# Attention with a spread schedule: heads normalised in pairs, and the output map and layer-norm statistics issued over 48 units

**Profiler page.** How to read it: one execution, slowest core, us unless ns; L and a number is a source line. 1 busy time by engine, 2 the same in 40 slices (tenths; PEclk the granted TensorE clock), 3 DMA queues, 4 the chain that set the end, 5 groups by cost and what they waited for, 6 DMA issues and landing times.

```text
span 1875.2 us, 22409 instructions; the slowest of 8 cores (1857.3 to 1875.2 us)
## 1 busy us (share of the span) xinstructions
PE 1691.6 (90%) x6768; PEld 1207.0 (64%) x6768; DVE 1203.3 (64%) x1342; ACT 994.9 (53%) x1469; POOL 2.5 (0%) x7
## 2 busy tenths in 40 slices
PE   6897999988988996369999999999999999999994
PEld 3674555644644654138777787776687777877772
DVE  2565799887888884335566656665565565566444
ACT  1565788687788772225445444455344454445441
POOL 0000000000000000000000000000000000000000
PEclk9898999998998997779999999999999999999997
DMA  7535300003003002332322333223152223223012
GB/s 220 134 102 156 100 12 9 7 9 96 10 10 96 10 6 96 100 131 74 110 71 88 111 91 104 92 91 112 57 158 88 93 85 106 92 93 115 24 40 90
DMA packets 73189, 153.91 MB, mean 82 GB/s; under 512 B 14680, under 2 KB 18792, under 8 KB 73072
## 3 DMA queue, kind: packets, MB, share of 16 engines
q1 hardware_dynamic: 68464, 144.09, 25.3%
q10 hardware_dynamic: 4608, 8.39, 1.3%
HBM read 127.16 MB, written 16.83 MB: 77 GB/s over the span
## 4 chain that ended last, share of the span: by engine, by line
PE 73%; DVE 9%; ACT 7%; issue 6%; DMA 3%; SPq 1%; DVEq 0%; ACTq 0%
PE psHa L707 12%; PE psHb L707 12%; PE psOa L725 9%; PE psOb L725 9%; PE psSb L564 3%; PE psUb L576 2%; PE psUb L577 2%; PE psSa L564 2%; PE psUa L576 2%; PE psUa L577 2%; PE psYa L622 1%; PE psHb L687 1%; PE psYb L626 1%; PE psHa L685 1%; ACT xr L1173 1%
## 5 line engine op out<-in xcount | busy, mean ns | idle before, releaser
L905 DVE SCALAR_TENSOR_TENSOR eB<-eA,xr 128x1024 fp32r<-128x1024 f32 x256 | 310.1, 1220 | 37.1 <-ACT eA L1177 20.8
L1212 ACT ACTIVATE w1A<-w1f 128x1024 fp32r<-128x1024 f32 x64 | 67.8, 1060 | 296.7 <-PE psHb L707 124.9
L725 PE MATMUL psOa<-hA,w2A 128*128 128x512 f32 x512 | 161.8, 397 | 24.9 <-DVE r L1009 21.7
L1173 ACT ACTIVATE xr<-psSa,Ub 128x1024 f32<-128x1024 f32 x128 | 144.1, 1126 | 70.3 <-PE psSa L564 63.7
L1225 ACT ACTIVATE hf<-evb,z1cols 128x128 f32<-128x128 f32 x500 | 158.4, 388 | 20.7 <-DVE hB L994 20.7
L725 PE MATMUL psOb<-hA,w2A 128*128 128x512 f32 x512 | 160.3, 394 | 0.4 <-DVE r L1009 0.4
L725 PE MATMUL psOa<-hB,w2B 128*128 128x512 f32 x512 | 158.9, 392 | 0.0
L707 PE MATMUL psHb<-zA,w1A 128*128 128x512 f32 x512 | 157.8, 389 | 0.2 <-issue 0.2
L1234 ACT ACTIVATE w2A<-w2f 128x512 fp32r<-128x512 f32 x128 | 80.5, 629 | 146.1 <-DVE w2f L975 51.4
L707 PE MATMUL psHa<-zA,w1A 128*128 128x512 f32 x512 | 157.9, 390 | 0.0
L725 PE MATMUL psOb<-hB,w2B 128*128 128x512 f32 x512 | 157.7, 389 | 0.0
(11 more groups left out here) (203 smaller groups left out, 2984.3 us busy)
## 6 DMA issues: line engine op xcount, KB each, us to landing
w1f<-w1p SPq DMA_DIRECT2D x64, 512.0 KB, 4.7
w2f<-w2p SPq DMA_DIRECT2D x128, 256.0 KB, 2.7
sqf<-z1d SPq DMA_DIRECT2D x20, 512.0 KB, 4.0
wqs<-wq SPq DMA_DIRECT2D x16, 512.0 KB, 8.2
xf<-xT SPq DMA_DIRECT2D x16, 512.0 KB, 5.0
wos<-woT SPq DMA_DIRECT2D x16, 512.0 KB, 4.5
xqb<-xT SPq DMA_DIRECT2D x32, 256.0 KB, 5.0
z1d<-xqb SPq DMA_DIRECT2D x32, 256.0 KB, 3.9
```

What stands on the lines that cost most here:

```text
L725: mm = e.matmul(psO[s][:, half * 512:(half + 1) * 512], w[:, ws], halves(hh, slot, half), start=(q == 0 and w is w2A), stop=(q == 3 and w ...
L905: e.scalar_tensor_tensor(eB[:, ss], eA[:, ss], -(CS - 1.0), xr[:, ss], op0=ALU.mult, op1=ALU.add).then_inc(v_eb)
L1173: e.activation(out=xr[:, ss], in_=psS[u % 2][:], func=AF.Exp, bias=Ub[:, col:col + 1], scale=1.0).then_inc(a_x)
```

**Starting point.**

| | before |
|---|---|
| time, median of 3 runs (lowest to highest) | 1870.95 us (1870.91 to 1876.46) |
| the profiled execution's own time / span of its slowest core | 1876.74 us / 1875.2 us |
| spans of the 8 cores | 1857.3 to 1875.2 us |
| busy share of the span: TensorE, VectorE, ScalarE | 90%, 64%, 53% |
| mean granted TensorE clock (share of full speed) | 0.960 to 0.968 |

**Reference program.**

```python
q = (x @ Wq.T).reshape(b, t, 8, 256)
kv_latent = x @ Wkv_down.T                       # rank 64
k = (kv_latent @ Wk_up.T).reshape(b, t, 8, 256)
v = (kv_latent @ Wv_up.T).reshape(b, t, 8, 256)
attn = softmax(einsum('bqhd,bkhd->bhqk', q, k) * 256 ** -0.5)
out = einsum('bhqk,bkhd->bqhd', attn, v).reshape(b, t, 2048)
x = layernorm(x + out @ Wo.T)
x = layernorm(x + ffn(x))     # 1024 -> 4096 -> 1024, gelu, a small token-dependent term in both weights
```

**Modification.** The side work is placed by tables over the units. The output map and the statistics of a block are 32 pieces at units 13 to 59 of the next block (one in about 1.5 units; in the last block 32 pieces in 37 units); the normalisation is 16 pieces in the first 12 units of the block after that (in the last block in units 53 to 62 of the same one). Every two heads are normalised as soon as both are done: their sums are moved to 128 partitions x 8, inverted there in one instruction, written to DRAM and read back spread over the partitions (`rb`); `spread_rc`, its four matmuls and the four long reciprocals are gone. The scaling and the split of `u` go by pairs as well, within the block. `b_map` is spread over units 3 to 58 of block 0. The list of who makes `eA` is computed from the side work of each unit. The loads of `xqb` and the stores of `z1` go by halves.

```diff
+def piece_slots(qi):
+    return [13 + i * (37 if qi == NQB - 1 else 48) // 32 for i in range(32)]
+def norm_slots(qi):
+    return [53 + k * 10 // 16 if qi == NQB - 1 else 64 + k * 12 // 16 for k in range(16)]
+PIECE, PIECE_AT, NORM = {}, {}, {}
+for _qi in range(1, NQB):
+    for _i, _r in enumerate(piece_slots(_qi)):
+        PIECE[64 * _qi + _r] = _i
+        PIECE_AT[_qi, _i] = 64 * _qi + _r
+    for _k, _r in enumerate(norm_slots(_qi)):
+        NORM.setdefault(64 * _qi + _r, []).append((_qi - 1, _k))
+SPLIT_AT = {}
+for _q in range(NQB - 1):
+    for _lc in range(4):
+        if _lc == 3:
+            SPLIT_AT[64 * _q + 75] = (_q, _lc)
+        elif _q == 0:
+            SPLIT_AT[64 + 3 + 2 * _lc] = (_q, _lc)
+        else:
+            SPLIT_AT[64 * _q + (38, 45, 59)[_lc]] = (_q, _lc)
+for _lc in range(3):
+    SPLIT_AT[64 * (NQB - 1) + (38, 45, 59)[_lc]] = (NQB - 1, _lc)
+BMAP = {3 + m * 57 // 32: m for m in range(32)}
+BTILE = {3 + (4 * i + 3) * 57 // 32 + 1: i for i in range(8)}
+WOLOAD = {3 + (2 * fc - fc % 4 - 4) * 57 // 32 + 1: fc for fc in range(4, 16)}
...
+def extra_work(u):
+    qi, r = divmod(u, 64)
+    act = vec = 0
+    if u >= 8 and r % 8 == 2:
+        act += 1
+    if u >= 16 and r % 16 == 9:
+        vec += 1
+    if u in SPLIT_AT:
+        act += 1
+        vec += 1
+    if qi == 0 and r in BTILE:
+        act += 1
+        vec += 1
+    vec += len(NORM.get(u, ()))
+    i = PIECE.get(u - 1)
+    if i is not None and i < 16 and i % 2 == 1:
+        vec += 1
+    i = PIECE.get(u + 2)
+    if i is not None and i >= 16 and i % 2 == 1:
+        act += 1
+    return act, vec
+def share_eA():
+    out, lead = [], 0.0
+    for u in range(NU):
+        act, vec = extra_work(u)
+        lead += (1.12 + 0.62 * act) - (1.22 + 0.68 * vec)
+        mine = lead + 1.12 / 2 <= 0.74 / 2 + 0.0
+        lead += 1.12 if mine else -0.74
+        lead = max(-1.6, min(1.6, lead))
+        out.append(mine)
+    return out
+EA_SHARE = share_eA()
 def scalar_makes_eA(u):
-    qi, r = divmod(u, 64)
-    if qi == 0:
-        return r % 5 in (1, 3)
-    return 4 <= r <= 13 or (16 <= r <= 30 and r % 2 == 0) or r == 48 or r >= 51
+    return EA_SHARE[u]
...
+    rsd = nc.dram_tensor("rsd", [4 * NQB, 1024], F32, kind="Internal").ap()
     ud = nc.dram_tensor("ud", [NTB, 4, TB], F32, kind="Internal").ap()
...
-    sums8 = sb(es_att, "sums8", [8, 512], F32, "right")
+    rsm = sb(es_att, "rsm", [128, 16], F32, "right")
+    rb = sb(es_att, "rb", [128, 2 * 512], F32, "right")
...
-        def load_xqb(qi):
-            ge(e, s_z1, 128 * qi)
-            if qi == 1:
+        def load_xqb(qi, half):
+            if qi > 0:
+                e.wait_ge(s_z1, 128 * (qi - 1) + (128 if qi == NQB - 1 else 64 * (half + 1)))
+            if qi == 1 and half == 0:
                 e.wait_ge(v_zc, 1)
-            for c in range(DC):
+            for c in range(4 * half, 4 * half + 4):
                 e.dma_start(out=xqb[:, c * 512:(c + 1) * 512],
-                            in_=xT[c * 128:(c + 1) * 128, qi * QBS:(qi + 1) * QBS]).then_inc(s_xq, 16)
-        def store_z1(qi, d0, d1):
-            for d in range(d0, d1):
+                            in_=xT[c * 128:(c + 1) * 128, qi * QBS:(qi + 1) * QBS]).then_inc(s_xq[half], 16)
+        def store_z1(qi, half):
+            for d in range(4 * half, 4 * half + 4):
                 e.wait_ge(v_n, 16 * qi + DC + d + 1)
                 e.dma_start(out=z1d[d * 128:(d + 1) * 128, qi * QBS:(qi + 1) * QBS],
                             in_=xqb[:, d * 512:(d + 1) * 512]).then_inc(s_z1, 16)
         def move_u(hq):
             qi, h = divmod(hq, H)
+            P_ = hq // 2
             us = ustage[:, (hq % 2) * 512:(hq % 2 + 1) * 512]
             e.wait_ge(a_us, hq + 1)
-            ge(e, v_us, 4 * qi)
+            ge(e, v_us, P_ - 3)
             e.dma_start(out=u_all[(h % 2) * 64:(h % 2) * 64 + 64, (h // 2) * 512:(h // 2 + 1) * 512],
                         in_=us[0:64, :]).then_inc(s_ua[hq % 2], 16)
-            e.dma_start(out=sums8[h:h + 1, :], in_=us[64:65, :]).then_inc(s_ua[hq % 2], 16)
+            ge(e, s_rd, 16 * (P_ - 1))
+            e.dma_start(out=rsm[(h % 2) * 64:(h % 2) * 64 + 64, (P_ % 2) * 8:(P_ % 2 + 1) * 8],
+                        in_=us[64:65, :].rearrange("o (p c) -> o p c", c=8)).then_inc(s_ua[hq % 2], 16)
+        def spread_r(P_):
+            e.wait_ge(v_rc, P_ + 1)
+            e.dma_start(out=rsd[P_].rearrange("(p c) -> p c", c=8),
+                        in_=rsm[:, (P_ % 2) * 8:(P_ % 2 + 1) * 8]).then_inc(s_rd, 16)
+            e.wait_ge(s_rd, 16 * (P_ + 1))
+            ge(e, v_un, P_ - 1)
+            for par in range(2):
+                e.dma_start(out=rb[64 * par:64 * par + 64, (P_ % 2) * 512:(P_ % 2 + 1) * 512],
+                            in_=bass.AP(tensor=rsd.tensor, offset=rsd.offset + P_ * 1024 + par * 512,
+                                        ap=[[0, 64], [1, 512]])).then_inc(s_rb[P_ % 2], 16)
         for fc in range(4):
             load_wo(fc)
@@ -345,18 +436,32 @@
         for fc in range(16):
             o = fc * 128 + 64 * ((fc // 2) % 2)
             e.dma_start(out=wvup[:, o:o + 64], in_=wvu[fc * 128:(fc + 1) * 128, :]).then_inc(s_wvu, 16)
-        load_xqb(0)
-        for fc in range(4, 16):
-            load_wo(fc)
-            if fc % 4 == 3:
-                move_u(fc // 4 - 1)
-        for hq in range(3, NQB * H):
-            qi, h = divmod(hq, H)
-            move_u(hq)
-            if qi > 0 and h == 7:
-                store_z1(qi - 1, 0, DC)
-                load_xqb(qi)
-        store_z1(NQB - 1, 0, DC)
+        load_xqb(0, 0)
+        load_xqb(0, 1)
+        for u in range(NU):
+            qi, r = divmod(u, 64)
+            if qi == 0 and r in WOLOAD:
+                load_wo(WOLOAD[r])
+            if u >= 8 and r % 8 == 3:
+                move_u(u // 8 - 1)
+            if u >= 16 and r % 16 == 6:
+                spread_r(u // 16 - 1)
+            if qi >= 2 and r == 9:
+                store_z1(qi - 2, 0)
+            if qi >= 2 and r == 12:
+                load_xqb(qi - 1, 0)
+                store_z1(qi - 2, 1)
+            if qi >= 2 and r == 14:
+                load_xqb(qi - 1, 1)
+            if qi == NQB - 1 and r == 61:
+                store_z1(NQB - 2, 0)
+                store_z1(NQB - 2, 1)
+        move_u(NQB * H - 1)
+        load_xqb(NQB - 1, 0)
+        load_xqb(NQB - 1, 1)
+        spread_r(4 * NQB - 1)
+        store_z1(NQB - 1, 0)
+        store_z1(NQB - 1, 1)
...
-        def spread_rc(q, lc):
-            if lc == 0:
-                e.wait_ge(v_rc, 4 * (q + 1))
-                e.wait_ge(v_sel, 4)
-                e.wait_ge(v_bt, 8)
-                ge(e, v_n, 16 * q)
-            if lc >= 2:
-                e.wait_ge(v_un, 4 * q + lc - 1)
-            e.matmul(psY[lc % 2][:], sel8[:, lc * 128:(lc + 1) * 128], sums8[:],
-                     start=True, stop=True).then_inc(pe_bc)
         def y_map(q, d, k):
             if d == 0 and k == 0:
                 e.wait_ge(v_us, 4 * (q + 1))
+                e.wait_ge(v_bt, 8)
+                ge(e, v_n, 16 * (q - 1) + DC)
             if d >= 2 and k == 0:
                 e.wait_ge(v_r1, DC * q + d - 1)
             for lc in (2 * k, 2 * k + 1):
@@ -634,22 +730,17 @@
                 scores(u + 2)
             if u > 0:
                 weighted(u - 1)
-            if qi == 0:
-                if 4 <= r < 36:
-                    b_map(r - 4)
-            else:
-                q = qi - 1
-                if 7 <= r <= 10:
-                    spread_rc(q, r - 7)
-                if 14 <= r <= 29:
-                    y_map(q, (r - 14) // 2, r % 2)
-                if 31 <= r <= 46 and r % 2 == 1:
-                    ln1_mean(q, (r - 31) // 2)
-                if 31 <= r <= 46 and r % 2 == 0:
-                    ln1_sq(q, (r - 32) // 2)
+            if qi == 0 and r in BMAP:
+                b_map(BMAP[r])
+            if u in PIECE:
+                i = PIECE[u]
+                if i < 16:
+                    y_map(qi - 1, i // 2, i % 2)
+                elif i % 2 == 0:
+                    ln1_mean(qi - 1, (i - 16) // 2)
+                else:
+                    ln1_sq(qi - 1, (i - 16) // 2)
         weighted(NU - 1)
-        for lc in range(4):
-            spread_rc(NQB - 1, lc)
         for d in range(DC):
             y_map(NQB - 1, d, 0)
             y_map(NQB - 1, d, 1)
...
-        def recip(q, k):
-            if k == 0:
-                e.wait_ge(s_ua[0], 128 * (q + 1))
-                e.wait_ge(s_ua[1], 128 * (q + 1))
-            e.reciprocal(sums8[:, k * 128:(k + 1) * 128], sums8[:, k * 128:(k + 1) * 128]).then_inc(v_rc)
-        def u_scale(q, lc):
-            us = u_all[:, lc * 512:(lc + 1) * 512]
-            e.wait_ge(pe_bc, 4 * q + lc + 1)
-            e.tensor_mul(us, us, psY[lc % 2][:]).then_inc(v_un)
+        def recip(P_):
+            rr = rsm[:, (P_ % 2) * 8:(P_ % 2 + 1) * 8]
+            e.wait_ge(s_ua[0], 32 * (P_ + 1))
```

(88 more changed lines are left out.)

**Outcome.** Run time went down by 1.5%.

The kernel after takes 0.9846 of the time before (95% interval 0.9811 to 0.988): 1870.95 us become about 1842 us, 29 us less. Its median over all four runs is 1861.57 us (1842.32 to 1914.55), because in two of them the cores of one die had a lower granted clock; the ratio and all that follows leave such runs out, so that 1842.32 and 1848.78 us stand against 1870.91 to 1876.48 us in four runs of the kernel before. 55 us less was forecast.

The account below looks back on a forecast made before the run. No engine was taken to limit the attention throughout; lumps of side work made different engines slowest. Blocks 1 to 3 give 45 us, block 0 8, behind the last unit 2: 55 off 1870.95, so 1816 us, range 1795 to 1843.

Parts of the forecast that it names:

- Blocks 1 to 3: Attention blocks 1 to 3: 15 us less in each of the three, 45 us together.
- sharing the work evenly: Attention blocks: side work spread so no lump makes another engine slowest; VectorE and ScalarE at 118 us each per block.
- block 0: First attention block: its map is spread as well, which should give 8 us.
- one lump among others: Attention blocks: side work comes in lumps, each making another engine the slowest; reciprocals counted at 3.7 us a block.
- 143 us: Attention: the length of a block before the change, from which 15 us was to go.
- 128 us for each block after: Attention blocks 1 to 3: estimated length after, above the floor because three engines so near each other will not all stay full.
- The floor: Attention block with work spread evenly: 116 us of TensorE, 118 us each of VectorE and ScalarE.
- Behind the last unit: After the last attention unit: one pair's trip through DRAM replaces four long reciprocals (3.39 us) and the spreading; 2 us less.
- The feed-forward part: The part after the attention: untouched by the change, so no gain or loss was counted.
- The way to slower: Attention: VectorE waits 5 us for late DRAM data in each of 16 pairs, 80 us of stalls, 1896 us; slower 0.04.

**Why the prediction had the direction right and the size wrong.**

The largest single cause of the measured gain is the normalising by pairs. Blocks 1 to 3 of the attention fell from 424.3 to 390.2 us (means of the eight cores), by 34.1 us; with the pairs alone, pieces staged and the list of who makes `eA` as before, they took 408.6 us, 15.7 less. The prediction put nearly all of its 45 us for these blocks on sharing the work evenly, by the placing of the output map and the statistics and by an even load of VectorE and ScalarE. Behind the pairs this gave the other 18.4 us, less than half of what was forecast: the new list 10.2 (to 398.4 us) and the spread pieces, added last, 8.2. Without the new list the spread pieces gave only 2.9, and without the pairs the new list gave 2.1 (422.2 us); spread pieces without the pairs were not run. That the direction came out right is in part luck, as nearly half of the gain of these blocks came from a stop that the prediction had hardly priced.

The step that failed outright is block 0. It was to give 8 us because its map is spread as well, and it took 3.5 us more, because ScalarE had to wait for each folded tile: with the copy of the tiles two units later it took 10.2 us less. The other misses are terms of the sum that were mis-sized. One by one:

- **What the pairs took away.** Before, each block had a stop in its first 16 units: the reciprocals of all eight heads, 0.93 us each, and four matmuls that spread them. On the slowest core TensorE was busy in 11.16 of 14.80 us ahead of it in block 2; then its granted clock fell to 1.2 GHz and a matmul of a unit took 0.43 us instead of 0.23. Not every stop brought this: on another core TensorE was busy in 11.09 of 14.80 us in the same units and kept 2.4 GHz. Whether the gaps or the four spreading matmuls bring the fall was not tried. Where the clock did not fall, the three blocks took 139.3, 138.8 and 137.9 us on single cores, 416.0 in sum; by that estimate the clock cost 8.3 us of the mean, and the stop itself the other 7.4 of the 15.7. With the pairs the clock stays at full speed in blocks 1 to 3 on all eight cores, with the pieces spread or staged. The Trainium skill's page "TensorE: Matmul & The Clock Gate", in its Part 1, says that the throttled state is the default and that activity releases it; the trace agrees in that the clock came back while TensorE was worked almost without gaps (14.40 of 14.90 us), and the core that kept its clock shows that a stretch busy in three quarters of the time does not by itself bring the fall. The prediction read the stop as one lump among others and priced the reciprocals at their busy time, 3.7 us a block; that left out the standstill and the clock: taking the stop out gave 15.7 us, or 5.2 a block.

- **Blocks 1 to 3: 45 us less forecast, 34.1 measured.** The length of a block before, 143 us, was read off a stretch that was not cut at the units; the three blocks took 424.3 and not 429 us. And 128 us for each block after, 384 in sum, was 6 us too little. Blocks 1 and 2 kept to it (123.8 and 128.5 us); block 3 took 137.9. The change puts the normalisation of a block into the first units of the block after the next, so block 1 has none, block 2 one and block 3 two, with VectorE busy for 111.51, 115.89 and 121.74 us on the slowest core, and block 3 has its pieces in 37 units instead of 48. With the pieces staged as before, block 3 took only 131.3 us: there the spreading costs 6.6 us, while it gives 10.7 in block 1, which has lost its normalisation to a later block, and 4.2 in block 2. How much of the 6.6 us is the second normalisation and how much the 37 units was not tried. The floor had been worked out for a mean block, and the diff showed that the blocks are no longer alike.

- **Block 0: 8 us less forecast, 3.5 us more measured.** The term is off by 11.5 us. The map was spread, but ScalarE's copy of a finished tile stands one unit behind its last matmul, and ScalarE runs ahead of TensorE; it stood there 14.1 us in eight waits. Before, such waits (18.8 us in eight) cost little, since TensorE was the limit in most of those units (busy in 72.37 of 75.30 us). With the two evictions two units later, and nothing else changed, block 0 took 125.2 us and the kernel 0.9765 of the time before. That is 6.7 us less than before, near the forecast; from unit 8 on it is 9.4 less (114.1 to 104.7 us on every core). So the idea of the term held, and what failed is that it gave the hand-over from TensorE to ScalarE no wait. In units 0 to 7 the kernel after lost 2.1 us, where the first folding matmul waits for a load of weights. With the folding staged as before block 0 took 134.1 us.

- **Behind the last unit: 2 us less forecast, 2.1 more measured.** The one pair's trip through DRAM was taken for less than the reciprocals and the spreading. On the slowest core the 4 KB of sums needed 6.83 us to land in DRAM (5.1 to 6.8 on the eight cores) and their spread copy 3.47 us. In the program eight loads of 256 KB are issued on the same queue just ahead of that store, and the trace shows that SyncE was still issuing them when the reciprocal was done: on the eight cores the store was issued 2.4 to 3.4 us after the reciprocal had ended. That the loads also slowed its landing is likely, as the same store took 1.4 us as the median of 16 (the load back 3.0 us), but no run puts it ahead of them. Up to the first matmul of the last output map the stretch took 0.6 us more than before (19.6 and 20.2 us); the other 1.5 us lie behind it and stay open. The Trainium skill's page "DMA: Bandwidth & Descriptors", section "Anatomy of one DMA", gives about 2.0 us as the fixed part of one on GpSimd's path, most of it the receipt of the write. The 1.4 us here are on another path, from SyncE, so no run here tests that figure.

- **The feed-forward part**, which the change does not touch, took 2.2 us more in the profile after (1047.3 and 1049.5 us). Six other kernels with the same part took 1047.2 to 1049.8 us, so this is no sure effect of the change; its cause stays open.

- **The way to slower did not come.** Late data for the scaling of a pair was the danger; in blocks 1 to 3 VectorE did not stand before any of its twelve scalings there (idle 0.0 us). The four units between reciprocal and scaling were enough.

Of the 28 us that were missing against the forecast (means of the cores, 55 against 27.0), block 0 accounts for 11.5, blocks 1 to 3 for 10.9, the stretch behind the attention for 4.1 and the feed-forward part for 2.2, less 0.7 that the start gave.

**What to carry to other kernels.**

Before a gain is put down to spreading, look for the one stop in the stage and at the granted clock behind it: a stage in which TensorE looks full at half clock is not bound by TensorE's work. When side work is spread, move what consumes it as well: an engine that runs ahead and meets a semaphore one unit behind its producer loses the time that the spreading was to give (10.2 us in one block here). A short store that the next stage waits for stands better ahead of bulk loads on the same queue: here it was issued behind eight of them, 2.4 to 3.4 us after its data were ready; the other order was not run. A table that shifts work from block to block wants a sum for each block, not one for the mean.

**What the runs showed of the hardware.**

The reciprocal on VectorE took 918 ns for 8 partitions x 128 and 196 ns for 128 partitions x 8, the same 1024 numbers: laid across the partitions it cost about a fifth. TensorE's clock at its half level lasted 3.4 to 20.5 us at a time in blocks 1 to 3 of the kernel before, and came on every core but in different blocks. Block 2 of one and the same program took from 138.8 to 147.2 us on the eight cores by it: 138.8 us without a fall, 141.9 with 6.8 us at the half level, 143.4 with 10.2, 144.9 or 145.0 with 13.7, and 147.2 with 20.5.
